# A recommendation tower: the first table's one-hot chunks packed two to a buffer, and the low parts subtracted in two steps

**Profile.** How to read it: one execution, slowest core, us unless ns; L and a number is a source line. 1 busy time by engine, 2 the same in 40 slices (tenths; PEclk the granted TensorE clock), 3 DMA queues, 4 the chain that set the end, 5 groups by cost and what they waited for, 6 DMA issues and landing times.

```text
span 118.0 us, 3851 instructions
## 1 busy us (share of the span) xinstructions
PE 108.5 (92%) x1588; PEld 91.9 (78%) x1588; DVE 93.2 (79%) x221; ACT 84.5 (72%) x207; POOL 77.1 (65%) x78
## 2 busy tenths in 40 slices
PE   4989898999999999999999879699999998977993
PEld 4956556778888888888897768698898977977991
DVE  3459979999999997979909799999999698578002
ACT  5077994794986979979594788755958499878221
POOL 2777778777786778878777777777677777300000
PEclk9999999999999999999999999999999999999999
DMA  2999957977959589498112222112222231100000
GB/s 53 354 393 394 344 217 238 347 269 197 403 107 396 190 258 266 99 402 270 50 44 69 47 50 71 51 46 69 51 58 56 50 74 50 46 0 6 0 0 1
DMA packets 8035, 17.96 MB, mean 152 GB/s; under 512 B 3153, under 2 KB 3921, under 8 KB 7890
## 3 DMA queue, kind: packets, MB, share of 16 engines
q1 hardware_dynamic: 5282, 12.93, 30.7%
q0 software_dynamic: 2304, 4.72, 15.3%
q10 hardware_dynamic: 432, 0.07, 0.3%
HBM read 17.45 MB, written 0.00 MB: 148 GB/s over the span
## 4 chain that ended last, share of the span: by engine, by line
PE 68%; DVE 18%; ACT 5%; DMA 4%; issue 3%; SPq 1%; DVEq 0%; ACTq 0%
PE hidden_ps L633 20%; PE gram_ps L633 16%; PE hidden_ps L700 10%; DVE pairs L440 8%; PE gram_ps L687 6%; PE turned L619 5%; DVE one_hot L403 4%; DMA whole<-hot_tables_dram 4%; DVE emb_t L359 3%; PE turned L700 3%; ACT pairs L541 3%; DVE low L410 2%; PE hidden_ps L717 2%; PE gram_ps L674 2%; PE gram_ps L768 2%
## 5 line engine op out<-in xcount | busy, mean ns | idle before, releaser
L343 POOL DMA_INDIRECT rows<-table_dram,row_idx x72 | 76.4, 1061 | 23.5 <-issue 21.0
L403 DVE TENSOR_SCALAR one_hot<-hot_id,numbers_sb 128x1024 fp32r<-128x1024 int32 (+1 forms) x56 | 35.0, 683 | 2.9 <-DMA hot_id<-hot_ids_dram 1.6
L541 ACT COPY pairs<-gram_ps 32x64 f32<-32x64 f32 x128 | 26.1, 204 | 8.9 <-PE gram_ps L687 3.4
L440 DVE COPY_PREDICATED pairs<-behind_sb,gram_ps 32x64 f32<-32x64 int32 x128 | 28.8, 225 | 2.6
L483 ACT CAST high<-whole 128x1024 fp32r<-128x1024 f32 x14 | 14.3, 1048 | 11.6 <-DMA whole<-hot_tables_dram 4.7
L410 DVE TENSOR_TENSOR low<-whole,high 128x1024 fp32r<-128x1024 f32 x14 | 17.0, 1217 | 2.3 <-ACT high L483 2.3
L687 PE MATMUL gram_ps<-emb_t 128*32 128x32 f32 x1024 | 14.8, 199 | 2.6 <-DVE pairs L440 0.8
L687 PEld LDWEIGHTS gram_ps<-emb_t 128*32 128x32 f32 x1024 | 12.4, 109 | 5.1 <-issue 4.5
L633 PE MATMUL hidden_ps<-one_hot,high 128*128 128x512 f32 x49 | 15.8, 403 | 0.4 <-ACT high L483 0.4
L633 PE MATMUL hidden_ps<-one_hot,low 128*128 128x512 f32 x49 | 15.4, 393 | 0.1
L359 DVE COPY emb_t<-turned 128x384 f32<-128x384 f32 (+1 forms) x16 | 11.6, 805 | 3.5 <-PE turned L619 3.4
(11 more groups left out here) (68 smaller groups left out, 117.6 us busy)
## 6 DMA issues: line engine op xcount, KB each, us to landing
whole<-hot_tables_dram SPq DMA_DIRECT2D x14, 512.0 KB, 5.2
hot_id<-hot_ids_dram SPq DMA_DIRECT2D x6, 512.0 KB, 3.9
rows<-table_dram,row_idx POOLq DMA_INDIRECT x72, 3.3
w_sb<-w_dram SPq DMA_DIRECT2D x1, 1024.0 KB
hot_id<-hot_ids_dram SPq DMA_DIRECT2D x2, 256.0 KB, 3.1
w_sb<-w_dram SPq DMA_DIRECT2D x1, 512.0 KB
parts_sb<-spread_high SPq DMA_DIRECT2D x4, 32.0 KB
parts_sb<-spread_low SPq DMA_DIRECT2D x4, 32.0 KB
```

Of the source, the lines that this page charges most:

```text
L343: pool.indirect_dma_start(rows[:, place * GATHERS + k, :], None, table, bass.IndirectOffsetOnAxis(row_idx[:, u * GATHERS + k:u * GATHERS + ...
L403: nc.vector.tensor_scalar(one_hot_of(j, c, n), hot_id[j % 2][:, 0:n], numbers_sb[:, c:c + 1], None, ALU.is_equal).then_inc(one_hot_ready, 1)
L440: last = nc.vector.copy_predicated(dst, mask.broadcast_to([QUAD, CHUNKS, tile[3]]), src)
L541: last = nc.scalar.copy(dst, src)
```

**Starting point.**

| what | value |
|---|---|
| time, median of 3 runs | 119.65 us (119.59 to 120.23) |
| the profiled execution's own time | 119.8 us |
| its span | 118.0 us |
| busy: PE, VectorE (DVE), ACT, GpSimd (POOL) | 108.5, 93.2, 84.5, 77.1 us |
| gathers (L343), 72 | 76.4 us busy, mean 1061 ns |
| compares into one_hot (L403), 56 | 35.0 us busy, mean 683 ns |
| subtractions into low (L410), 14 | 17.0 us busy, mean 1217 ns |
| rounding into high (L483), 14 | 14.3 us busy, mean 1048 ns |

**Task.**

```python
e = jnp.stack([tbl_0[ids[:, 0]], ..., tbl_31[ids[:, 31]]], axis=1)   # 512 x 32 x 128, float32
dot = jnp.einsum('bnd,bmd->bnm', e, e)
z = dot[:, iu, ju]                                  # pairs above the diagonal
h = jnp.concatenate([z, dense_ctx], axis=1)         # dense_ctx: 512 x 16
h = jnp.maximum(h @ W_top1 + b_top1, 0.0)           # 512 wide
h = jnp.maximum(h @ W_top2 + b_top2, 0.0)           # 256 wide
y = h @ W_top3
```

**Patch.** The first duo holds one table, so that its one-hots are 512 wide where a buffer holds 1024. Its chunks now go two to a buffer, VectorE makes six of them, and ACT makes chunk 6 (into `last_hot[1]`) ahead of everything else, and chunk 7 as before. The first table's low part is subtracted after the sixth chunk. In the second duo, the subtractions come after the chunks 2, 5 and 6. From the third duo on, each low part is subtracted in two halves, with a compare between them. TensorE multiplies five chunks of the first duo and three of the second by the high parts before it goes to the low parts, table by table; before it was four and four, chunk by chunk.

```diff
+FIRST_CHUNKS = 6
...
-LOWS = [{3: (0,)}, {3: (1, 2), 5: (3,), 6: (4,)}]
-LOWS += [{3: range(DUO_AT[j + 1], DUO_AT[j + 1] + 1), 6: range(DUO_AT[j + 1] + 1, DUO_AT[j + 2])}
-         for j in range(2, DUOS - 1)] + [{}]
-HIGHS_FIRST = [ONE_HOTS, ONE_HOTS] + [0] * (DUOS - 2)
+ALL = slice(0, HOT_CHUNKS)
+FRONT, BACK = slice(0, HOT_CHUNKS // 2), slice(HOT_CHUNKS // 2, HOT_CHUNKS)
+LOWS = [{FIRST_CHUNKS - 1: [(0, ALL)]}, {2: [(1, ALL), (2, ALL)], 5: [(3, ALL)], 6: [(4, ALL)]}]
+for j in range(2, DUOS - 1):
+    at = {}
+    for n, i in enumerate(range(DUO_AT[j + 1], DUO_AT[j + 2])):
+        at[3 + 2 * n] = [(i, FRONT)]
+        at[4 + 2 * n] = [(i, BACK)]
+    LOWS.append(at)
+LOWS.append({})
+
+HIGHS_FIRST = [5, 3] + [0] * (DUOS - 2)
...
+def chunks_before(j):
+
+    return FIRST_CHUNKS + (j - 1) * LAST_CHUNK if j else 0
+
+
+def buffer_of(j, c):
+
+    before = FIRST_CHUNKS // 2 + (j - 1) * LAST_CHUNK if j else 0
+    return before + (c // 2 if j in (0, LAST_DUO) else c)
...
-                sp.wait_ge(one_hot_ready, LAST_CHUNK * (j - 1))
+                sp.wait_ge(one_hot_ready, chunks_before(j - 1))
...
             def compare(j, c):
-                k = j * LAST_CHUNK + (c if j < LAST_DUO else c // 2)
+                k = buffer_of(j, c)
                 n = DUO_SIZES[j] * n_batch
                 if k >= ONE_HOTS:
                     dve.wait_ge(one_hot_used, k - ONE_HOTS + 1)
...
-            def split_low(i):
-                dve.wait_ge(high_ready, i + 1)
-                if i >= 4:
-                    dve.wait_ge(duo_done, duo_of(i - 4) + 1)
-                nc.vector.tensor_tensor(low[i % 4][:], whole[i % WHOLES][:], high[i % 4][:].bitcast(F32), ALU.subtract
-                                        ).then_inc(low_ready, 1)
+            def split_low(i, chunks):
+                if chunks is not BACK:
+                    dve.wait_ge(high_ready, i + 1)
+                    if i >= 4:
+                        dve.wait_ge(duo_done, duo_of(i - 4) + 1)
+                done = nc.vector.tensor_tensor(low[i % 4][:, chunks, :], whole[i % WHOLES][:, chunks, :],
+                                               high[i % 4][:, chunks, :].bitcast(F32), ALU.subtract)
+                if chunks is not FRONT:
+                    done.then_inc(low_ready, 1)
...
-                for c in range(LAST_CHUNK):
+                for c in range(LAST_CHUNK if j else FIRST_CHUNKS):
                     compare(j, c)
-                    for i in LOWS[j].get(c, ()):
-                        split_low(i)
+                    for i, chunks in LOWS[j].get(c, ()):
+                        split_low(i, chunks)
...
+            def square_distance(j, column):
                 n = DUO_SIZES[j] * n_batch
                 act.wait_ge(hot_id_in[j % 2], 16 * (j // 2 + 1))
...
+            def compare_seventh():
+
+                square_distance(0, HOT_CHUNKS + 1)
+                act.wait_ge(distance_ready, 1)
+                nc.scalar.activation(last_hot[1][:, 0, :], distance[:, 0:n_batch], ACT.Relu, bias=1.0, scale=-1.0
+                                     ).then_inc(seventh_ready, 1)
...
             act.wait_ge(numbers_in, 16)
+            compare_seventh()
             round_high(0)
             compare_last(0)
...
                 alone = HIGHS_FIRST[j]
-                for c in range(alone):
-                    pe.wait_ge(one_hot_ready, j * LAST_CHUNK + c + 1)
-                    for t, i in enumerate(tables):
-                        if c == 0:
-                            pe.wait_ge(high_ready, i + 1)
+                for t, i in enumerate(tables):
+                    pe.wait_ge(high_ready, i + 1)
+                    for c in range(alone):
+                        wait_for_chunk(c)
                         product(high, t, c, c == 0, False)
                 for t, i in enumerate(tables):
-                    pe.wait_ge(high_ready, i + 1)
                     pe.wait_ge(low_ready, i + 1)
                     for c in range(alone):
                         used = product(low, t, c, False, False)
-                        if i == tables[-1]:
+                        if i == tables[-1] and frees_buffer(c):
                             used.then_inc(one_hot_used, 1)
```

More of the change, by code:

```diff
@@ L155, in build_tower @@
         unused = sb("unused", [P, 1])
-        numbers_sb = sb("numbers_sb", [P, HOT_CHUNKS + 1])
+        numbers_sb = sb("numbers_sb", [P, HOT_CHUNKS + 2])
         hot_id = [sb(f"hot_id{w}", [P, 2 * n_batch], I32) for w in range(2)]
@@ L226, in build_tower @@
         last_hot_ready = sem("last_hot_ready")
+        seventh_ready = sem("seventh_ready")
         duo_done = sem("duo_done")
@@ L262, in one_hot_of @@
         def one_hot_of(j, c, n):
[L264 to L267, removed]
+            buffer = one_hot[buffer_of(j, c) % ONE_HOTS]
+            if j in (0, LAST_DUO):
+                return buffer[:, c % 2, :]
+            return buffer[:].rearrange("p t s -> p (t s)")[:, 0:n]
         @block.sync
@@ L483, in round_high @@
                 nc.scalar.copy(high[i % 4][:], whole[i % WHOLES][:]).then_inc(high_ready, 1)
+            def square_distance(j, column):
+                n = DUO_SIZES[j] * n_batch
+                act.wait_ge(hot_id_in[j % 2], 16 * (j // 2 + 1))
+                nc.scalar.activation(distance[:, 0:n], hot_id[j % 2][:, 0:n], ACT.Square,
+                                     bias=numbers_sb[:, column:column + 1]).then_inc(distance_ready, 1)
+            def compare_seventh():
[3 more added lines that the diff above has]
+                                     ).then_inc(seventh_ready, 1)
             def compare_last(j):
                 n = DUO_SIZES[j] * n_batch
-                act.wait_ge(hot_id_in[j % 2], 16 * (j // 2 + 1))
-                if j >= 1:
+                if j == 0:
+                    act.wait_ge(seventh_ready, 1)
+                else:
                     act.wait_ge(last_hot_ready, j)
[L491 to L495, removed]
+                    act.wait_ge(duo_done, max(j - 1, 1))
+                square_distance(j, HOT_CHUNKS)
+                act.wait_ge(distance_ready, j + 2)
                 nc.scalar.activation(last_hot[j % 2][:].rearrange("p t s -> p (t s)")[:, 0:n], distance[:, 0:n], ACT.Relu,
@@ L629, in look_up, with wait_for_chunk, frees_buffer @@
                     pe.wait_ge(duo_placed, j - 1)
-                def product(part, t, c, first, last):
-                    hot = last_hot[j % 2] if c == LAST_CHUNK else one_hot[(j * LAST_CHUNK + c) % ONE_HOTS]
-                    return nc.tensor.matmul(sums[t], part[tables[t] % 4][:, c, :], hot[:, t, :], start=first, stop=last)
-                alone = HIGHS_FIRST[j]
-                for c in range(alone):
-                    pe.wait_ge(one_hot_ready, j * LAST_CHUNK + c + 1)
-                    for t, i in enumerate(tables):
-                        if c == 0:
-                            pe.wait_ge(high_ready, i + 1)
+                def wait_for_chunk(c):
+                    if c == LAST_CHUNK:
+                        pe.wait_ge(last_hot_ready, j + 1)
+                    elif j == 0 and c == FIRST_CHUNKS:
+                        pe.wait_ge(seventh_ready, 1)
+                    else:
+                        pe.wait_ge(one_hot_ready, chunks_before(j) + c + 1)
+                def product(part, t, c, first, last):
+                    if c == LAST_CHUNK:
+                        hot = last_hot[j % 2][:, t, :]
+                    elif j == 0:
+                        hot = one_hot_of(j, c, n_batch) if c < FIRST_CHUNKS else last_hot[1][:, 0, :]
+                    else:
+                        hot = one_hot[buffer_of(j, c) % ONE_HOTS][:, t, :]
+                    return nc.tensor.matmul(sums[t], part[tables[t] % 4][:, c, :], hot, start=first, stop=last)
+                def frees_buffer(c):
+                    return c < LAST_CHUNK if j else c % 2 and c < FIRST_CHUNKS
+                alone = HIGHS_FIRST[j]
+                for t, i in enumerate(tables):
+                    pe.wait_ge(high_ready, i + 1)
+                    for c in range(alone):
+                        wait_for_chunk(c)
                         product(high, t, c, c == 0, False)
                 for t, i in enumerate(tables):
-                    pe.wait_ge(high_ready, i + 1)
                     pe.wait_ge(low_ready, i + 1)
@@ L656, in look_up @@
                             used = product(part, t, c, c == 0 and part is high, c == LAST_CHUNK and part is low)
-                    used.then_inc(one_hot_used if c < LAST_CHUNK else duo_done, 1)
+                    if c == LAST_CHUNK:
+                        used.then_inc(duo_done, 1)
+                    elif frees_buffer(c):
+                        used.then_inc(one_hot_used, 1)
             def look_up_last(half):
@@ L667, in look_up_last @@
                     if c < LAST_CHUNK:
-                        pe.wait_ge(one_hot_ready, LAST_DUO * LAST_CHUNK + c + 1)
```

(4 more changed lines are left out.)

**Predicted.** Two streams bound the kernel: TensorE's one-hot products, fed late by VectorE, and GpSimd's 72 gathers. The lesser of 2.1 us (start) and about 1.6 us (gathers: some 2 less perhaps 0.3) gave 118.1 us, between 117.2 and 119.4 us.

**After the run.** Change in run time: -1.3%.

The changed kernel takes 118.16 us (118.02 to 118.57, four runs) beside 119.79 us for the kernel before in the same series: a ratio of 0.987, 95% interval 0.985 to 0.989. That is 1.6 us less. The profiled execution took 118.28 us, with a span of 116.5 us.

What follows compares the result with a forecast made beforehand.

Steps and rivals of the forecast that it cites:

- The start: First two duos: VectorE runs without a wait from 4.65 us, so the third duo's products begin about 2.1 us earlier.
- ACT's making the seventh chunk: First table: ACT makes this one-hot while it would wait for the table, sparing VectorE one of its compares (0.42 us each).
- TensorE keeps it through the look-ups, whose own pace stays: From the third duo on: TensorE holds the 2.1 us lead, its look-ups running at an unchanged pace.
- The cap by the gathers: Last block's second set: transposes wait for a gather issued at 95.47 us, so the gathers' gain limits the whole gain.
- The gathers' gain: GpSimd's gathers: some 2 us won by fewer stalls, less perhaps 0.3 us at the start, about 1.6 us.
- some 2 us from the halves: From the third duo on: about 3.3 us of gather stalls shrink to 0.2 us on average per duo.
- 0.3 us at the start: Start: gathers perhaps lose this much because five whole subtractions move closer together.
- the compare between the pieces: From the third duo on: 0.7 us compares space 0.6 us halves to about the gathers' own 1.32 us pace.
- counter-case: Gathers: each added piece stalls one by 0.3 us, the set lands about 1 us later, 120.6 us; slower given 0.06.
- The lesser of 2.1 and about 1.6 us: Kernel's end: the smaller of TensorE's earlier start and the gathers' gain sets the time, 118.1 us.

**Why the prediction was right in its time, and where it was wrong.**

The forecast was 118.1 us; 118.16 us was measured. The time came out, but by another sum than the one given, and that it agrees so closely is luck. A duo below is a group of up to two small tables that TensorE looks up together.

- **The main cause of the measured outcome** is two things that are each worth nothing alone: VectorE's stall-free start, which puts TensorE 2.0 us ahead at the third duo, and shorter subtractions (two halves each), which let the gathers end 2.15 us earlier, so that TensorE can keep that lead. The new start alone took 119.71 us and the halves alone 120.25 us, beside 119.94 us before; together they take 118.16 us, beside 119.79 us in that series.
- **The start came out as forecast, in part by luck.** The forecast had the third duo begin 2.1 us earlier, with VectorE running without a wait. It began 2.02 us earlier (19.30 us against 21.32), with VectorE idle for 0.16 us in place of 2.14 us. Two misses cancelled in it: VectorE's work up to the third duo's first one-hot took 14.04 us, not about 14.5, and the ids landed 0.46 us later. One part was given too much weight: ACT's making the seventh chunk. With that chunk back on VectorE the third duo began at 19.11 us and the kernel took 118.35 us, not to be told from 118.16. What is left is the packing of two chunks to a buffer and the order that goes with it; these two were not tested apart.
- **"TensorE keeps it through the look-ups, whose own pace stays" missed.** The third duo took 8.0 us instead of 7.67, since the half subtractions put off its seventh one-hot; another 0.2 us went between 60 and 80 us, for a reason that was not isolated. Of 2.02 us, 1.52 us reached the end. With the two halves adjacent the third duo took 7.67 us again.
- **The cap by the gathers was read from a row that did not show it.** The forecast took an idle time of 0.23 us ahead of late transposes, put down to a gather's DMA, for the wait that sets the tail. The chain of waits of the kernel before says otherwise:

```profile
97.29 0.64 ACT h L547 x2
97.92 0.04 issue
97.96 0.60 PE hidden_ps L724 x4
98.56 0.37 PE turned L619 x2
```

  TensorE was busy with layer 3, which had waited for ACT, and the transposes followed at once. The same 0.22 us stands before these transposes with their gather issued 2.2 us earlier, in the changed kernel, and 3.7 us earlier, with the new start, whole subtractions and three gathers left out. And halves alone, which brought the gathers 2.7 us forward, won nothing. So the gathers were not what ended the kernel before.
- **Yet the cap lay close behind.** With the new start and whole subtractions TensorE stood idle for 2.5 us in all until late gathers landed (in that kernel's slowest run), and leaving out three of its gathers brought it from 119.71 to 117.39 us, some of which may be an earlier start (its third duo began at 18.86 us, that of the slowest run at 20.09). Leaving out the same three in the changed kernel moved it by 0.17 us, within its spread (118.16 to 117.99): the halves had lifted the limit. How close the kernel before stood to it can be estimated from its gather issued at 92.97 us, whose transposes began at 97.11 us. With the 4.1 us from issue to landing that one late gather took in the run with the new start alone, it lands at 97.1 us, with nothing to spare; with the 2.5 us of the kernel's own last gather, 1.6 us are to spare.
- **The gathers' gain was forecast at about 1.6 us and was 2.15 us.** The forecast took some 2 us from the halves and gave back 0.3 us at the start; both terms were too small. From the 14th gather to the last, where the subtractions are halved, the gathers took 74.72 us in place of 77.50: 2.8 us won, not 2. Up to the 14th, beside the whole subtractions of the start, they lost 0.63 us (23.59 us against 22.96), not 0.3. And the compare between the pieces, which the forecast made the reason, is not needed: with the halves adjacent the gathers' mean was 1028 ns, as short as with the compare between (1032 ns), and with whole subtractions 1080 ns. The forecast's counter-case, that each added piece stalls a gather by 0.3 us, did not come.
- **The sum.** "The lesser of 2.1 and about 1.6 us" gave 118.1 us because the gain forecast for the gathers happened to be close to what TensorE's lead shrank to: 1.5 us. The gathers' real gain, 2.15 us, was not what set the end.

**What to carry to other kernels.**

Two streams that meet at the end may have to be moved together, as here: before shortening one, find how far behind it the other one lies, by leaving out a part of that other one and timing it. An idle time put down to a DMA need not be a wait for it, as the 0.22 us here was not; follow the chain of waits through the same moment. Where GpSimd issues gathers beside VectorE, the length of a single VectorE instruction can be a cost of its own: two adjacent halves in place of each whole subtraction took the kernel with the new start from 119.71 to 117.85 us. Try cutting long ones in two, adjacent if an order behind them must hold.

**What the runs showed of the hardware.**

A gather's issue on GpSimd that begins while a subtraction or a compare runs on VectorE ends about 0.8 us after that instruction's end in these traces. In the kernel before, a gather that began 0.54 us into a subtraction ended 0.83 us after it, and one at 25.53 us, inside a compare that ended at 25.74 us, ended 0.81 us after it. In the late part, where VectorE's instructions are mostly selections of 0.2 us, every gather takes 0.94 or 0.95 us. Length alone does not hold a gather: one that began at 86.72 us, 0.44 us into a copy of transposed rows out of PSUM of 0.83 us, took 0.94 us all the same. A gather that began 0.13 us before a subtraction (22.96 and 23.09 us) was not held by it: it took 1.02 us and ended 0.82 us after the compare in which it began.

The Trainium skill, page "SBUF — State Buffer", section "SBUF: two separate sides", states that VectorE and GpSimd share one pair of ports as an exclusive lock, and that whichever instruction starts first holds it to its end. Of VectorE's instructions it counts those in a two-port mode and, only against a GpSimd instruction that reads SBUF, those with two SBUF inputs. It also states that a DMA issued from GpSimd waits beside a two-port instruction, since its descriptors cannot be written. The gathers here agree with holding by whole instructions: 1.50 us beside a subtraction of 1.21 us, 0.96 us beside two adjacent ones of 0.68 us, each begun just over 0.5 us in. The subtractions have two SBUF inputs; the compares, which read one tensor and a scalar for each partition, hold gathers too (1.02 us). That a port is what holds them, no run here shows.

Gathers do not all land alike. The last gather of the kernel before, issued at 100.46 us, took 2.5 us from issue to landing; the one that the tail of the new start with whole subtractions waited for took 4.1 us. What made it slow was not looked into.
